# First aggregation: low terms written over the loaded messages, eight loads in flight, one-hots of every third piece on ScalarE

**Trace summary.** The page is one execution under the profiler, slowest core; times in us unless marked ns, Lnnn a source line. Parts: engine busy times, 40 slices in busy tenths (PEclk is TensorE's granted clock), DMA queues, the critical chain, the costliest instruction groups (busy, mean ns, idle before and its releaser), DMA issues.

```text
span 4627.5 us, 87464 instructions
## 1 busy us (share of the span) xinstructions
PE 3915.2 (85%) x28087; PEld 3400.4 (73%) x28087; DVE 3748.7 (81%) x9345; ACT 2969.1 (64%) x6106; POOL 3175.9 (69%) x3177
## 2 busy tenths in 40 slices
PE   1688888888788888886688999999899989899898
PEld 1688888878677677774467777777777877787788
DVE  8798889889688888886568878887888888878886
ACT  3798889889844444444356666666666666666665
POOL 0466776667677777773777777777777777777751
PEclk6799999999999999998579999999999999999999
DMA  7798998888799888887434444444444444444431
GB/s 233 275 322 320 327 331 322 313 303 294 274 311 313 293 299 310 284 301 210 136 97 120 115 125 116 120 116 124 116 119 117 125 115 120 117 124 116 116 97 43
DMA packets 323806, 928.78 MB, mean 201 GB/s; under 512 B 50896, under 2 KB 132896, under 8 KB 320848
## 3 DMA queue, kind: packets, MB, share of 16 engines
q0 software_dynamic: 153216, 483.15, 31.8%
q1 hardware_dynamic: 167960, 426.60, 28.6%
q10 hardware_dynamic: 2172, 13.35, 0.8%
HBM read 597.06 MB, written 325.83 MB: 199 GB/s over the span
## 4 chain that ended last, share of the span: by engine, by line
PE 31%; DVE 17%; DMA 17%; ACT 12%; POOL 12%; issue 10%; SPq 1%; DVEq 0%; ACTq 0%; POOLq 0%
POOL X L1259 7%; DMA X<-h,tabT 7%; PE ps L1408 6%; DMA msgd<-A,tabT 5%; PE ps L1429 4%; DMA L<-msgd 4%; ACT A L868 3%; PE ps L1298 3%; PE ps L1205 2%; POOL mL L1158 2%; PE ps L772 2%; DVE gL L1276 2%; PE ps L803 2%; PE ps L1013 2%; PE ps L804 1%
## 5 line engine op out<-in xcount | busy, mean ns | idle before, releaser
L1259 POOL DMA_INDIRECT X<-h,tabT x1620 | 1602.0, 989 | 594.0 <-issue 386.1
L1287 ACT ACTIVATE gH<-X,tabT 128x256 fp32r<-128x256 f32 x1080 | 533.0, 506 | 525.4 <-DMA X<-h,tabT 508.9
L917 POOL DMA_INDIRECT msgd<-A,tabT x464 | 574.1, 1237 | 331.7 <-ACT A L868 216.0
L868 ACT ACTIVATE A<-ps,A 128x256 f32<-128x256 f32 x1856 | 743.5, 517 | 79.1 <-PE ps L804 76.5
L1276 DVE SCALAR_TENSOR_TENSOR gL<-X,tabT,gH 128x256 fp32r<-128x256 f32 x1080 | 515.4, 477 | 217.8 <-ACT gH L1287 215.4
L1271 DVE TENSOR_SCALAR s<-iota,tabT 128x125 fp32r<-128x125 f32 x1800 | 572.6, 335 | 0.8
L803 PE MATMUL ps<-winH,DT 128*128 128x256 f32 x1856 | 512.2, 307 | 50.3 <-issue 34.0
L1141 ACT ACTIVATE mH<-L 128x1280 fp32r<-128x1280 f32 (+1 forms) x267 | 307.7, 1165 | 370.0 <-DMA L<-msgd 344.6
L1158 POOL TENSOR_TENSOR mL<-L,mH 128x256 fp32r<-128x256 f32 x267 | 384.1, 1439 | 145.1 <-ACT mH L1141 81.6
L1300 PE MATMUL ps<-gH,s 128*125 128x256 f32 x1200 | 401.3, 335 | 93.9 <-ACT gH L1287 60.8
L804 PE MATMUL ps<-winL,DT 128*128 128x256 f32 x1856 | 472.3, 286 | 0.0
(11 more groups left out here) (268 smaller groups left out, 10655.7 us busy)
## 6 DMA issues: line engine op xcount, KB each, us to landing
L<-msgd SPq DMA_DIRECT2D x200, 650.0 KB, 6.0
L<-msgd SPq DMA_DIRECT2D x200, 520.0 KB, 5.7
A<-sbd SPq DMA_DIRECT2D x58, 805.0 KB, 6.6
msgd<-A SPq DMA_DIRECT2D x100, 390.0 KB
X<-h,tabT POOLq DMA_INDIRECT x1620, 2.8
winR<-h SPq DMA_DIRECT2D x116, 128.0 KB
A<-in_x SPq DMA_DIRECT2D x10, 1120.0 KB
h<-A ACTq DMA_DIRECT2D x10, 1120.0 KB
```

Of the source, the lines that this page charges most:

```text
L868: e.activation(M[:, n, 0:F], psum[4 + v % 4][:, (n % 2) * F:(n % 2 + 1) * F], ACT.Identity, scale=M[:, n, F + 2:F + 3]).then_inc(evc, 1)
L917: e.indirect_dma_start(msgd, bass.IndirectOffsetOnAxis(ap=idxI[g % 4][:, t:t + 1], axis=0), msg[g % 3][:, t * 4 * RW:(t + 1) * 4 * RW], No ...
L1259: e.indirect_dma_start(B.G[c % GRL], None, h2, bass.IndirectOffsetOnAxis(ap=tab3[:, c, 0:1].bitcast(I32), axis=0)).then_inc(gatl[c % GRL], 16)
L1287: e.activation(B.gH[c % HR2][:, :], B.G[c % GRL], ACT.Identity, scale=w_).then_inc(g_hi, 1)
```

**Starting point.**

- time, median of 3 runs: 4618.5 us (4618.49 to 4625.36)
- profiled execution: its own time, span: 4629.22 us, 4627.5 us
- busy over the span: PE 85%, DVE 81%, POOL 69%, ACT 64%
- first and last matmul of the stage (L1205): 1270.9 and 2111.8 us
- the stage from 1650 to 1750 us: busy: PE 86%, DVE 86%, POOL 76%, ACT 43%
- the same: granted TensorE clock, DMA share, GB/s: 0.99, 0.90, 319

**Computes.**

```python
def _spmm_plus_eye(rows, cols, vals, X):
    msgs = vals[:, None] * X[cols]
    agg = jax.ops.segment_sum(msgs, rows, num_segments=N)
    return agg + X
support = feature @ W1
out = _spmm_plus_eye(rows, cols, vals, support)      # the change acts here
out = _batchnorm_relu(out, gamma, beta)
out = _spmm_plus_eye(rows, cols, vals, out @ W2)
...
x = x + _L0_gnn_ref(_layernorm(x), src, dst, edge_weight, W1, W2, gamma, beta)
x = x + _L0_ffn_ref(_layernorm(x)[None], ...)[0]
```

**Modification.** The low term of a split piece is written over its messages in the load buffer (`low`, an fp32r view of the same memory), so the `mL` tiles go and there are eight load buffers; every load now waits for the matmuls of the piece eight before. The one-hot of a whole piece is made by ScalarE, a Square for each column and one Relu for the piece, relu(1 - (place - iota)^2). The one-hot of a split piece stays on VectorE, with one tensor_scalar for each column, against an iota whose rows of five stand six apart, in place of one tensor_tensor for the piece. Those that use a one-hot wait for ScalarE (`r_sela`) or VectorE (`r_sel`).

```diff
-LR, HR, SRD = 6, 3, 4
+LR, HR, SRD = 8, 3, 4
 class Read:
-                self.L = [st(f"L{i}", PC * RW) for i in range(LR)]
+                with ExitStack() as first:
+                    self.L = [first.enter_context(nc.sbuf_tensor(f"L{i}", [P, PC * RW], F32)) for i in range(LR)]
+                self.low = [st(f"low{i}", PC * RW, FR) for i in range(LR)]
-                self.mL = [st(f"mL{i}", PC * F, FR) for i in range(HR)]
+                self.iota = self.gap[:, 0:R // 5 * IOW].rearrange("p (a b) -> p a b", b=IOW)[:, :, 0:5]
+                self.one = self.gap[:, R // 5 * IOW:R // 5 * IOW + 1]
+        def selected(e, u):
+            v = split_upto(u, whole)
+            if whole(u):
+                e.wait_ge(r_sela, u + 1 - v)
+            else:
+                e.wait_ge(r_sel, v)
 def sp_read(e, B):
                     e.wait_ge(r_tab, u - LR + 1)
-                    if whole(u - LR):
-                        e.wait_ge(r_mm, u - LR + 1)
-                    else:
-                        e.wait_ge(r_lo, split_upto(u - LR, whole))
-                        e.wait_ge(r_lop, split_upto(u - LR, whole))
+                    e.wait_ge(r_mm, u - LR + 1)
 def act_read(e, B):  # high(u)
+                e.wait_ge(ldm[u % LR], 16 * (u // LR + 1))
                 if whole(u):
+                    if u >= SRD:
+                        e.wait_ge(r_mm, u - SRD + 1)
+                    ...
+                    for k in range(n):
+                        e.activation(S3[:, k, :], iota_f[:, 0:R], ACT.Square, bias=L3[:, k, F + 1:F + 2], scale=-1.0).then_inc(r_sq, 1)
+                    e.wait_ge(r_sq, sum(PIECES[x][2] for x in range(u + 1) if whole(x)))
+                    e.activation(S3, S3.bitcast(F32), ACT.Relu, bias=B.one, scale=-1.0).then_inc(r_sela, 1)
                     return
 def pool_read(e, B), pe_read(e, B):
-                e.wait_ge(r_sel, u + 1)
+                selected(e, u)
 def dve_read(e, B, own):  # parts(u)
+                if whole(u):
+                    return
                 ...
-                e.tensor_tensor(S3, iota_f[:, 0:R].rearrange("p (o f) -> p o f", o=1).broadcast_to([P, n, R]),
-                                L3[:, :, F + 1:F + 2].broadcast_to([P, n, R]), ALU.is_equal).then_inc(r_sel, 1)
+                for k in range(n):
+                    m = e.tensor_scalar(S3[:, k, :].rearrange("p (a b) -> p a b", b=5), B.iota, L3[:, k, F + 1:F + 2], None, ALU.is_equal)
+                m.then_inc(r_sel, 1)
```

More of the change, by code:

```diff
@@ L353, in build @@
         ldm = [sem_1(f"ldm{k}") for k in range(LR)]
-        r_hi, r_sel, r_lo, r_lop, r_tab, r_mm, r_add = (sem_1(n) for n in ("r_hi", "r_sel", "r_lo", "r_lop", "r_tab", "r_mm", "r_add"))
+        r_hi, r_sel, r_sq, r_sela, r_lo, r_lop, r_tab, r_mm, r_add = (sem_1(n) for n in ("r_hi", "r_sel", "r_sq", "r_sela", "r_lo", "r_lop", "r_tab", "r_mm", "r_add"))
         g_sel, g_hi, g_lo, g_mm, g_add = (sem_1(n) for n in ("g_sel", "g_hi", "g_lo", "g_mm", "g_add"))
@@ L1102, in st @@
                     return stack.enter_context(nc.sbuf_tensor(name, [P, n], dt))
-                self.L = [st(f"L{i}", PC * RW) for i in range(LR)]
+                with ExitStack() as first:
+                    self.L = [first.enter_context(nc.sbuf_tensor(f"L{i}", [P, PC * RW], F32)) for i in range(LR)]
+                self.low = [st(f"low{i}", PC * RW, FR) for i in range(LR)]
                 self.mH = [st(f"mH{i}", PC * F, FR) for i in range(HR)]
-                self.mL = [st(f"mL{i}", PC * F, FR) for i in range(HR)]
                 self.S = [st(f"S{i}", PC * R, FR) for i in range(SRD)]
                 self.aT = [st("aT0", 1024), self.L[0][:, 0:1024]]
+                self.gap = st("gap", R // 5 * IOW + 1)
+                self.iota = self.gap[:, 0:R // 5 * IOW].rearrange("p (a b) -> p a b", b=IOW)[:, :, 0:5]
+                self.one = self.gap[:, R // 5 * IOW:R // 5 * IOW + 1]
             def of(self, u):
@@ L1111, in of @@
                 L3 = self.L[u % LR].rearrange("p (k r) -> p k r", r=RW)[:, 0:n, :]
-                H, Lo = (t[terms_slot(u)][:, 0:n * F].rearrange("p (k f) -> p k f", f=F) for t in (self.mH, self.mL))
-                return n, L3, H, Lo, self.S[u % SRD][:, 0:n * R].rearrange("p (k f) -> p k f", f=R)
+                H = self.mH[terms_slot(u)][:, 0:n * F].rearrange("p (k f) -> p k f", f=F)
+                low = self.low[u % LR].rearrange("p (k r) -> p k r", r=RW)[:, 0:n, 0:F]
+                return n, L3, H, low, self.S[u % SRD][:, 0:n * R].rearrange("p (k f) -> p k f", f=R)
+        def selected(e, u):
[4 more added lines that the diff above has]
+                e.wait_ge(r_sel, v)
         def acc_load(e, i):
@@ L1136, in high @@
                 n, L3, H, Lo, S3 = B.of(u)
+                e.wait_ge(ldm[u % LR], 16 * (u // LR + 1))
                 if whole(u):
+                    if u >= SRD:
+                        e.wait_ge(r_mm, u - SRD + 1)
+                    if u == 1:
+                        e.wait_ge(r_sel, 1)
+                    for k in range(n):
+                        e.activation(S3[:, k, :], iota_f[:, 0:R], ACT.Square, bias=L3[:, k, F + 1:F + 2], scale=-1.0).then_inc(r_sq, 1)
+                    e.wait_ge(r_sq, sum(PIECES[x][2] for x in range(u + 1) if whole(x)))
+                    e.activation(S3, S3.bitcast(F32), ACT.Relu, bias=B.one, scale=-1.0).then_inc(r_sela, 1)
                     return
-                e.wait_ge(ldm[u % LR], 16 * (u // LR + 1))
                 terms_free(e, u, r_mm)
@@ L1158, in pool_read, with dve_read @@
                     e.tensor_tensor(Lo[:, 0:1, :], L3[:, 0:1, 0:F], H[:, 0:1, :].bitcast(F32), ALU.subtract).then_inc(r_lop, 1)
-                e.wait_ge(r_sel, u + 1)
+                selected(e, u)
                 e.tensor_copy(tab3[:, b * KC + k:b * KC + k + n, :], L3[:, :, F:F + 3]).then_inc(r_tab, 1)
-        def dve_read(e, B):
+        def dve_read(e, B, own):
+            own.done(e.tensor_copy(B.iota, iota_f[:, 0:R].rearrange("p (a b) -> p a b", b=5)))
+            own.done(e.memset(B.one, 1.0))
+            e.wait_ge(own.s, own.n)
             def parts(u):
                 n, L3, H, Lo, S3 = B.of(u)
+                if whole(u):
+                    return
                 e.wait_ge(ldm[u % LR], 16 * (u // LR + 1))
@@ L1167, in parts @@
                     e.wait_ge(r_mm, u - SRD + 1)
-                e.tensor_tensor(S3, iota_f[:, 0:R].rearrange("p (o f) -> p o f", o=1).broadcast_to([P, n, R]),
-                                L3[:, :, F + 1:F + 2].broadcast_to([P, n, R]), ALU.is_equal).then_inc(r_sel, 1)
[L1170 to L1173, removed]
+                for k in range(n):
+                    m = e.tensor_scalar(S3[:, k, :].rearrange("p (a b) -> p a b", b=5), B.iota, L3[:, k, F + 1:F + 2], None, ALU.is_equal)
+                m.then_inc(r_sel, 1)
+                e.wait_ge(r_hi, split_upto(u, whole))
+                terms_free(e, u, r_mm)
+                e.tensor_tensor(Lo[:, 1:n, :], L3[:, 1:n, 0:F], H[:, 1:n, :].bitcast(F32), ALU.subtract).then_inc(r_lo, 1)
             parts(0)
@@ L2090, in ordered @@
                 own = Own(own_f)
-                dve_read(e, RB)
+                dve_read(e, RB, own)
                 dve_bn(e, own)
```

**Estimate beforehand.** VectorE, with little slack, was taken to bound the stage, with loads as what remained; 38 us more for one-hots, less 35 for subtractions and 29 for loads, gave -26 us, plus a few for GpSimd: 4588 us (4530 to 4650).

**After the run.** Change in run time: -1.3%.

The changed kernel took 4562.85 us (median of 4 runs, 4559.33 to 4568.18), the kernel before 4621.07 us beside it: a ratio of 0.987, 95% interval 0.9855 to 0.9886, or 58 us less. The stage of the change, from its first to its last matmul, went from 1270.9 to 2111.8 us (841 us) to 1262.4 to 2043.7 us (781 us), 60 us less in the profiled executions. What follows the stage takes as long as before (2516 and 2515 us). That the stage also starts 8.5 us earlier says nothing: over the eight kernels profiled here, all the same up to that point, it starts between 1262 and 1274 us.

The account below looks back on a forecast made before the run.

Parts of the forecast that it names:

- VectorE's own work hardly changes: VectorE in the changed stage: whole pieces' one-hots save 121 us, split pieces' tensor_scalars add 159, shorter subtractions return some 35.
- The loads, 29 us: Eight buffers start loads some 3 us earlier, removing most of VectorE's 21 us wait of 600: 29 us over the stage.
- Adding the terms: The forecast's sum over the stage: 38 - 35 - 29 = -26 us, plus a few us for GpSimd.
- Contention with GpSimd: Old one-hots, 662 to 1348 ns, contend with GpSimd's two-input work; subtractions on both engines shorten, some 35 us on VectorE.
- VectorE caps that: TensorE's 64 us of 600 waiting behind GpSimd's low terms shrink too, but VectorE limits what this gains.
- ScalarE has room: ScalarE, waiting 242 us of 600 for loads, can take about 2.1 us more per whole piece.
- The strongest way to the other side: Tensor_scalars cost full 0.335 us, contention stays, ScalarE delays dense products: +38 us, about 4656 us; slower given 0.26.

**Why the prediction was right on direction and too small in size.**

The main cause: before the change two limits lay close together, the loads with six buffers and VectorE's load, and the change moved both. Each alone gives little. As ratios to the kernel before, with a middle row for loads that leave out the last two of their five or four columns and so land sooner, while all later work stays:

| | one-hots as before | one-hots of the change |
|---|---|---|
| six buffers | 1 | 1.0018 (1.0004 to 1.0031) |
| six buffers, loads of 3/5 or 2/4 of the bytes | 0.9938 (0.9921 to 0.9954) | 0.9878 (0.9861 to 0.9894) |
| eight buffers | 0.9954 (0.9938 to 0.997) | 0.987 (0.9855 to 0.9886), the change |

With eight buffers alone VectorE is full: over 600 us it works for 529.6 and waits 61.3 at the dense products with W1. With the new one-hots alone the loads are what is waited for: their share of the chain of waits goes from 22.3 to 31.7%. The two effects alone would make 0.9954 x 1.0018 = 0.997, some 13 us; together they made 58 us. The length of the stage by itself, one profiled execution each, agrees: 841 us before, 813 with eight buffers alone, 846 with the new one-hots alone, 781 with both. And of the new one-hots it is those on ScalarE that count: with eight buffers and ScalarE's one-hots, but the old tensor_tensor for the split pieces, the ratio was 0.9878, while with the tensor_scalars and without ScalarE's it was 0.994. TensorE's granted clock is not what made the difference: over the same 600 us it was 0.97 of full speed before and 0.99 after, but 1.00 with eight buffers alone, which gave only 21 us.

The forecast was 4588 us (4530 to 4650) against 4562.85 us, 30 us less than before where 58 us were measured.

- **"VectorE's own work hardly changes"** is the step that failed, in a size. It put 159 us more for the tensor_scalars of the split pieces against 121 us saved on the whole ones, and 35 us back from shorter subtractions: +3 us. VectorE's busy time in the stage fell from 716.8 to 648.5 us, 68 us. The 1202 tensor_scalars took 322.9 us, 0.269 us each, not the 0.335 us of the forecast; so all one-hots on VectorE went from 360.7 to 322.9 us, where the forecast had them rise by 38. Each still shows 0.33 us, but in a row they overlap. The trace of the kernel before had this already: two in a row of the very instruction that the price was taken from took 0.59 us together (start us, us, engine, line), so that the second started 0.255 us behind the first:

```profile
2203.81 0.59 DVE L1271 TENSOR_SCALAR s<-iota,tabT 128x125 fp32r<-128x125 f32 x2
```

  At 0.335 + 3.5 x 0.255 = 1.23 us for a piece of 4.5 columns, 267 pieces come to an estimated 328 us, close to the 322.9 measured. VectorE's subtractions went from 331.3 to 299.2 us: the 35 us for this were about right.
- **The loads, 29 us** was about right for the part by itself, and so was its reason, that VectorE would wait less for loads: with eight buffers alone the kernel took 21 us less, and VectorE's wait for loads went from 21.0 to 6.6 us of 600, an estimated 20 us over the stage. In the whole change this wait went only to 14.5 us, so the term does not carry over; ScalarE's wait for loads, which the forecast only mentions, went from 242 to 28.6 us.
- **Adding the terms** was wrong as a method here. A sum takes it that each term is worth the same without the others; the table shows that they are not. With VectorE's measured 68 us less in place of the forecast's 3 more, the same sum would come to some 97 us less, where 58 were measured. That the total came within a factor of two was luck of signs: a VectorE term taken as nothing, and a sum that lets each term count in full.
- **Contention with GpSimd** was seen rightly: GpSimd's subtraction went from 1424 to 807 ns, TensorE's 64 us behind it to 3.6 us. No gain from it was seen, though no run isolates it. With the old tensor_tensor back for the split pieces and all else of the change kept, the subtraction was long again (1189 ns) and the time cannot be told from that of the change; but VectorE also had 24 us less to do of 600 there, so two effects may cancel. With VectorE full in both (eight buffers, no one-hots on ScalarE), going from tensor_tensors to tensor_scalars took the subtraction from 1439 to 748 ns and the ratio from 0.9954 to 0.994, within the noise: as forecast, "VectorE caps that".
- **ScalarE has room** held: it makes a whole piece's one-hot in 1.54 us of Squares and 0.82 us of Relu (five columns), about the 2.1 us forecast for 4.5 columns, and its busy time rose from 256 to 478 us of 600 without becoming the limit. The strongest way to the other side, ScalarE holding up the dense products, cost VectorE 15 us of 600 there (59.3 us in 34 waits, 74.7 in 38, so some of it comes from more dense products in the stretch), far from outweighing the rest; its other two conditions, the full 0.335 us and contention as before, did not hold.

Why six buffers were short is shown in part. Cutting the bytes of the loads, with the waits for buffers unchanged, released the whole gain of the new one-hots (1.0018 to 0.9878), and so did two more buffers with whole loads (0.987): it was how early loads landed that bound, not how much can be moved. With six buffers the load queue waited longest for the matmuls of whole pieces, which hold their buffers until then: 296.2 us of 600 in 95 waits before, 339.1 us in 93 with the new one-hots. In the chain of the kernel with the new one-hots and six buffers two kinds of load stand out, some of about 6 us and, about every 85 us, one of 9 to 14 us that was issued just behind the load of ten blocks of the accumulator (L90 and L91 of the kernel):

```profile
1622.09 6.30 DMA L<-msgd
...
1631.03 3.57 SPq L91
...
1635.14 12.12 DMA L<-msgd
...
1657.07 5.97 DMA L<-msgd
```

(start us, us, what). In the changed kernel only the long kind is left in the chain, six of 10 to 13 us:

```profile
1446.73 2.15 SPq L91
...
1448.98 12.20 DMA L<-msgd
...
1682.71 11.81 DMA L<-msgd
...
1841.42 10.23 DMA L<-msgd
```

How much each kind costs was not measured, since no run moved the accumulator's loads.

**What to carry to other kernels.**

When two limits lie within a few per cent of each other, price a change to either by asking what the other allows, not by a sum; a part that gives nothing alone may be half of a pair. To see that an engine is full, add its busy time and the waits that it cannot avoid (here those at the dense products with W1): with eight buffers alone, 591 of 600 us said more than 88% busy. Before a short instruction is priced from its shown duration, look in the trace at how long two of them take in a row (here 0.59 us where each shows 0.335). And a wait that vanishes, as TensorE's behind GpSimd, has not become time until the chain shows nothing in its place.

**What the runs showed of the hardware.**

Short VectorE instructions in a row overlap: five tensor_scalars of 330 ns took 1.34 us, four 1.08 us, so the next one starts some 0.25 us behind the one before, and the count times the shown duration overstates them by 23% (1202 x 0.331 = 398 us against 322.9 us busy).

GpSimd's subtraction of 128x256 depends on what VectorE does beside it: 1424 to 1439 ns on average where all one-hots are tensor_tensors, 748 to 807 ns with the tensor_scalars and eight buffers, 1009 ns with the tensor_scalars and six. Single rows show that it is not the one-hots alone. With the new one-hots and six buffers, of 189 subtractions between 1350 and 1950 us the 66 that had only tensor_scalars beside them at first (in their first 0.7 us) took 0.72 to 0.75 us, and the 61 that had only VectorE's own subtraction beside them took 1.44 to 1.73 us:

```profile
1546.52 1.08 DVE L1197 TENSOR_SCALAR S<-gap,L 128x125 fp32r<-128x125 f32 x4
1546.62 0.74 POOL L1180 TENSOR_TENSOR low<-L,mH 128x256 fp32r<-128x256 f32 x1
...
1549.53 0.96 DVE L1201 TENSOR_TENSOR low<-L,mH 128x768 fp32r<-128x768 f32 x1
1549.63 1.45 POOL L1180 TENSOR_TENSOR low<-L,mH 128x256 fp32r<-128x256 f32 x1 [0.75 <-ACT mH L1163]
```

The second kind is 61 of 189 there and 18 of 206 in the changed kernel. The Trainium skill, in "GPSIMD Engine Reference", section 1 Specifications, says that GpSimd shares its SBUF interfaces with VectorE and contends with instructions that have two SBUF inputs. The trace agrees, with the numbers just given.

ScalarE's Square over 125 columns, with its bias from a column of the message, took 385 ns (median of 598). The Trainium skill, in "ScalarE: Activation LUTs", section "What ACT_TABLE_LOAD costs", gives about 280 ns plus 0.833 ns a column for such a bias, which makes 384 ns as an estimate. The trace agrees.
